# Eight cores, two layers of attention and experts: the head of the kernel reordered, first scores in four pieces

### What is the reference?

```python
def _layernorm(x, eps=1e-05):
    return (x - mean(x)) / sqrt(var(x) + eps)          # over the last axis

def xcond(q, ctx, tau, delta, Wq, bq, Wk, bk, Wv, bv, Wo, bo):   # 16 heads of 8
    qh, kh, vh = heads(q @ Wq.T + bq), heads(ctx @ Wk.T + bk), heads(ctx @ Wv.T + bv)
    scores = einsum('blhe,bshe->bhls', qh, kh) * tau + delta     # both layers: / sqrt(8)
    out = einsum('bhls,bshd->blhd', softmax(scores / sqrt(8)), vh)
    return out @ Wo.T + bo

def ffn(x, Wg, W1, b1, W2, b2):                        # 8 experts of 512, top 2
    g = gates(x @ Wg)                                  # two of eight are not zero
    h = act(x @ W1[e] + b1[e])                         # relu in layer 0, gelu in layer 1
    return sum_e g[e] * (h @ W2[e] + b2[e])

# x: (16, 128, 128), ctx_1024: (16, 128, 128), all float32
x = x + xcond_L0(_layernorm(x), ctx_1024, ...)
x = x + ffn_L0(_layernorm(x), ...)
x = x + xcond_L1(_layernorm(x), ctx_1024, ...)
x = x + ffn_L1(_layernorm(x), ...)
```

### What was edited?

The load of ScalarE's Exp table stands at the head of its order, ahead of the first copy. W_v and the value bias of layer 0 are sent in the same transfer as W_q (192 KB, 64 before), and the transfer with half of the context holds 128 KB (256 before); layer 0's values become one piece for each batch (v0), on a bank each. The first scores fA are four pieces of four matmuls, each with its own reduction for the maxima, in place of two pieces of eight. Batch 1's layer-0 keys (key0:1) stand behind the first sums. The orders of all three engines are new from end to end, and six more fills are in it in all.

```diff
@@ -47,10 +47,11 @@
 
 
 CTX0 = 2 * P
-VALUE0 = CTX0 + T
-X_B1 = VALUE0 + P
-BV0 = X_B1 + P
-N_CTX = BV0 + P
+X_B1 = CTX0 + T
+N_CTX = X_B1 + P
+
+S_QUERY, S_VALUE, S_BV = 0, P, 2 * P
+N_SECOND = S_BV + P
 
 
 L_DELTA = 0
-fill:18,3,0 fill:2,6,1 key0:0 xT1:0,0 value:0 q:0,0,0 q:0,0,1 key0:1 fA:0 fA:1 fT:0 fBq:0 fT:1 fB:0,0 fB:0,1 fB:1,0 fS:0,0 fS:0,1
-fS:0,2 fS:0,3 fS:1,0 xT1:0,1 fS:1,1 fS:1,2 fS:1,3 key1:0 q:0,1,0 fill:3,5,2 wo:0,0 fill:4,5,3 value:1 A:0,1 xT2:0,0 fill:4,6,4
-H:0,0,0,0 lg:0,0 H:0,0,0,1 fill:1,7,5 H:0,0,1,0 mT:0,1,1 mT:0,1,0 Y:0,0,0,0 Y:0,0,0,1 H:0,0,5,0 H:0,0,5,1 B:0,1,0 H:0,0,2,0
-H:0,0,1,1 Y:0,0,1,0 O:0,1,0 O:0,1,1 D:0,1,0 D:0,1,1 H:0,0,3,0 Y:0,0,1,1 H:0,0,3,1 D:0,1,2 H:0,0,4,0 D:0,1,3 Y:0,0,3,0 O:0,1,2
-H:0,0,2,1 O:0,1,3 Y:0,0,3,1 Y:0,0,2,0 H:0,0,4,1 wo:0,1 Y:0,0,2,1 H:0,0,7,0 Y:0,0,5,0 H:0,0,7,1 Y:0,0,4,0 Y:0,0,5,1 H:0,0,6,0 xT2:0,1
...
+fill:15,3,0 fill:2,6,1 key0:0 xT1:0,0 v0:0 fill:2,5,2 q:0,0,1 q:0,0,0 fill:4,7,3 fA:1 fA:0 fA:3 fA:2 v0:1 fill:3,3,4 fT:0 fT:1 fBq:0
+fB:0,0 fB:0,1 fB:1,0 fS:0,0 fS:0,1 fS:0,2 fS:0,3 xT1:0,1 fS:1,0 fS:1,1 fS:1,2 fS:1,3 fill:2,7,5 q:0,1,0 key0:1 fill:1,5,6 wo:0,0
+fill:8,5,7 A:0,1 fill:1,6,8 xT2:0,0 value:1 H:0,0,0,0 key1:0 H:0,0,0,1 H:0,0,5,0 mT:0,1,0 lg:0,0 mT:0,1,1 H:0,0,5,1 H:0,0,1,0
+B:0,1,0 H:0,0,4,0 Y:0,0,0,0 H:0,0,4,1 Y:0,0,0,1 H:0,0,2,0 D:0,1,0 D:0,1,1 D:0,1,2 D:0,1,3 O:0,1,0 O:0,1,1 O:0,1,2 O:0,1,3 H:0,0,3,0
+H:0,0,1,1 wo:0,1 Y:0,0,1,0 H:0,0,6,0 H:0,0,2,1 Y:0,0,1,1 Y:0,0,2,0 H:0,0,7,0 gT:0,0 H:0,0,3,1 xT2:0,1 Y:0,0,2,1 Y:0,0,3,0 lg:0,1
+Y:0,0,3,1 H:0,0,7,1 Y:0,0,4,0 Y:0,0,4,1 Y:0,0,5,0 Y:0,0,5,1 H:0,0,6,1 gb:0,0 H:0,1,0,0 Y:0,0,7,0 Y:0,0,6,0 Y:0,0,7,1 Y:0,0,6,1
...
@@ -99,15 +100,19 @@
 
     kind, at = piece[0], piece[1:]
     if kind == "key0":
-        return (2,) if at[0] else (7,)
+        return (7,)
     if kind == "key1":
         return (7,)
     if kind == "value":
-        return (6,) if at[0] else (0,)
+        return (6,)
+    if kind == "v0":
+        return (1,) if at[0] else (0,)
     if kind == "fill":
         return ()
-    if kind == "fA" or kind == "fB" and at[0]:
-        return tuple(range(4)) if at[0] else tuple(range(4, 8))
+    if kind == "fA":
+        return tuple(range(4)) if at[0] % 2 else tuple(range(4, 8))
+    if kind == "fB" and at[0]:
+        return tuple(range(4))
     if kind == "fB":
         return () if at[1] else (7,)
     if kind == "fBq":
@@ -383,14 +388,18 @@
                         last = pe.matmul(bank_of(piece)[:, place * T:(place + 1) * T], attn_weight(1, f"k{place}"), ctx_t,
                                          start=True, stop=True)
                     last.then_inc(attn_full, 1)
+                elif kind == "v0":
+                    b, = piece[1:]
+                    pe.wait_ge(in_ctx[b], 16)
+                    pe.wait_ge(in_second, 16)
+                    pe.matmul(bank_of(piece)[:, 0:P], ctx_t[:, tokens(b)], attn_weight(0, "v"), start=True, stop=True)\
+                      .then_inc(attn_full, 1)
                 elif kind == "value":
-                    layer = piece[1]
                     pe.wait_ge(in_ctx[0], 16)
                     pe.wait_ge(in_ctx[1], 16)
-                    if layer:
-                        pe.wait_ge(in_attn_w, 16)
+                    pe.wait_ge(in_attn_w, 16)
                     for b in range(NB):
-                        last = pe.matmul(bank_of(piece)[:, tokens(b)], ctx_t[:, tokens(b)], attn_weight(layer, "v"), start=True, stop=True)
+                        last = pe.matmul(bank_of(piece)[:, tokens(b)], ctx_t[:, tokens(b)], attn_weight(1, "v"), start=True, stop=True)
                     last.then_inc(attn_full, 1)
                 elif kind in ("xT1", "xT2"):
                     layer, b = piece[1:]
@@ -405,18 +414,17 @@
                         pe.wait_ge(in_second, 16)
                     pe.matmul(bank_of(piece)[:, 0:P], attn_weight(layer, "q"), xt[:, b, :], start=True, stop=True).then_inc(attn_full, 1)
                 elif kind == "fA":
-                    half, = piece[1:]
-                    for n in range(2):
-                        pe.wait_ge(*read_out(("q", 0, 0, n)) if half else (first_query_step[n], 1))
+                    j, = piece[1:]
+                    pe.wait_ge(*read_out(("q", 0, 0, j - 2)) if j > 1 else (first_query_step[j], 1))
                     pe.wait_ge(*read_out(("key0", 0)))
-                    for j in range(2 * half, 2 * half + 2):
-                        for u in range(HG):
-                            last = pe.matmul(bank[4 * (1 - half) + u][:, columns(j % 2)], q_tile[quadrant(u), 0, j, :],
-                                             k_tile[quadrant(u), 0, HEAD_OF[j], tokens(0)], start=True, stop=True)
+                    for u in range(HG):
+                        last = pe.matmul(bank[4 * (1 - j % 2) + u][:, columns(j // 2)], q_tile[quadrant(u), 0, j, :],
+                                         k_tile[quadrant(u), 0, HEAD_OF[j], tokens(0)], start=True, stop=True)
                     last.then_inc(attn_full, 1)
                 elif kind == "fT":
                     half, = piece[1:]
-                    pe.wait_ge(*read_out(("fA", half)))
+                    for n in range(2):
+                        pe.wait_ge(*read_out(("fA", 2 * half + n)))
                     for n in range(2):
                         last = pe.transpose(bank_of(piece)[:, columns(n)], max_slice(0, 2 * half + n), ident)
                     last.then_inc(attn_full, 1)
@@ -444,7 +452,7 @@
 
                     half, u = piece[1:]
                     if u == 0:
-                        pe.wait_ge(*read_out(("value", 0)))
+                        pe.wait_ge(*read_out(("v0", 0)))
                         pe.wait_ge(den_w_ready, 1)
                     pe.wait_ge(*read_out(("fB", 1, 0) if half else ("fBq", 0), 4 * (1 - half) + u - u % 2))
                     for n in range(2):
@@ -490,7 +498,7 @@
 
                     layer, b, u = piece[1:]
                     if u == 0:
-                        pe.wait_ge(*read_out(("value", layer)))
+                        pe.wait_ge(*read_out(("value", 1) if layer else ("v0", b)))
                     pe.wait_ge(*read_out(("B", layer, b, 0), first_bank(b) + u))
                     for j in range(UNITS):
                         at = (HG * u + j) * VW
@@ order of ACT @@
-            turned(0, 0); keys(0); first_query(0); first_query(2); keys(1); load_table(ACT.Exp, 0); first_maxima_turned()
-            first_exponential(0, 0); first_exponential(0, 2); first_exponential(1, 0); first_exponential(1, 2); turned(0, 1)
-            queries(0, 1); late_keys(); stream(0, 0); hidden_units(0, 0, 0, 0); hidden_units(0, 0, 0, 1); router_exponential(0)
...
+            load_table(ACT.Exp, 2); turned(0, 0); keys(0); first_query(0); first_query(2); first_maxima_turned()
+            first_exponential(0, 0); first_exponential(0, 2); first_exponential(1, 0); first_exponential(1, 2); queries(0, 1)
+            keys(1); stream(0, 0); hidden_units(0, 0, 0, 0); hidden_units(0, 0, 5, 0); router_exponential(0)
+            hidden_units(0, 0, 5, 1); exponential(0, 1, 0); exponential(0, 1, 1); exponential(0, 1, 3); exponential(0, 1, 2)
+            late_keys(); hidden_units(0, 0, 4, 1); hidden_units(0, 0, 3, 0); hidden_units(0, 0, 6, 0); hidden_units(0, 0, 2, 1)
...
@@ functions of DVE @@
-            def values(layer):
-                piece = ("value", layer)
+            def spread(layer, b, source, bv):
+                wide = v_sb[:, layer, b, :].rearrange("p (u z) -> p u z", z=V_STEP)[:, :, 0:UNITS * VW]
+                return dve.tensor_tensor(wide.rearrange("p u (j w) -> p u j w", w=VW)[:, :, :, 0:HD],
+                                         source.rearrange("p (u j e) -> p u j e", u=HG, e=HD),
+                                         bv.rearrange("p (u j e) -> p u j e", u=HG, e=HD), ALU.add)
+
+            def first_values(b):
+                piece = ("v0", b)
                 dve.wait_ge(*full(piece))
                 dve.wait_ge(v_zeros, 1)
-                spread = v_sb[:, layer, :, :].rearrange("p b (u z) -> p b u z", z=V_STEP)[:, :, :, 0:UNITS * VW]
-                if layer:
-                    dve.wait_ge(in_late, 16)
-                bv = late_sb[:, C_BV1:C_BV1 + P] if layer else ctx_sb[:, BV0:BV0 + P]
+                dve.wait_ge(in_second, 16)
+                spread(0, b, bank_of(piece)[:, 0:P], second_sb[:, S_BV:S_BV + P]).then_inc(reading(piece), 1)
+
+            def late_values():
+                piece = ("value", 1)
+                dve.wait_ge(*full(piece))
+                dve.wait_ge(in_late, 16)
                 for b in range(NB):
-                    ins = dve.tensor_tensor(spread[:, b, :, :].rearrange("p u (j w) -> p u j w", w=VW)[:, :, :, 0:HD],
-                                            bank_of(piece)[:, tokens(b)].rearrange("p (u j e) -> p u j e", u=HG, e=HD),
-                                            bv.rearrange("p (u j e) -> p u j e", u=HG, e=HD), ALU.add)
```

(94 more changed lines are left out.)

35 lines of the change are left out of this document (3 added, 32 removed).

### Where does the old version spend its time?

One profiled execution on the slowest core, in us unless ns is written; L12 is line 12 of the kernel. 1 busy time (PEld: TensorE's weight loads), 2 busy tenths in 40 slices (PEclk: granted clock), 3 DMA queues, 4 the chain that ended last, 5 costly groups with the idle time before them and its releaser, 6 DMA issues.

```text
span 104.8 us, 2888 instructions; the slowest of 8 cores (103.7 to 104.8 us)
## 1 busy us (share of the span) xinstructions
PE 98.7 (94%) x1098; PEld 88.6 (84%) x1098; DVE 62.6 (60%) x209; ACT 52.0 (50%) x150; POOL 10.7 (10%) x21
## 2 busy tenths in 40 slices
PE   5996799999999999999899999999999999999991
PEld 4785567779887799999798999988988999999990
DVE  5803954789763677777966376659843844642331
ACT  0028245535364221354382933684789446777540
POOL 7500020020000001020000002530000022300000
PEclk9999999999999999999999999999999999999999
DMA  2999999999997100000000000000000000000000
GB/s 42 182 276 293 320 330 355 303 314 358 334 319 250 39 0 0 6 3 0 0 6 0 0 6 0 3 0 0 0 6 0 0 6 0 0 25 9 0 0 25
DMA packets 3503, 9.99 MB, mean 95 GB/s; under 512 B 401, under 2 KB 1057, under 8 KB 3490
## 3 DMA queue, kind: packets, MB, share of 16 engines
q1 hardware_dynamic: 3328, 9.60, 29.5%
q10 hardware_dynamic: 162, 0.21, 0.6%
HBM read 9.68 MB, written 0.13 MB: 94 GB/s over the span
## 4 chain that ended last, share of the span: by engine, by line
PE 92%; issue 3%; DVE 2%; ACT 1%; ACTq 0%
PE banks L540 30%; PE banks L547 29%; PE banks L364 5%; PE banks L470 3%; PE banks L485 3%; PE banks L508 3%; PE banks L497 3%; PE banks L453 2%; PE banks L406 1%; PE banks L477 1%; PE banks L373 1%; DVE max_cols L771 1%; PE banks L400 1%; PE banks L375 1%; PE banks L517 1%
## 5 line engine op out<-in xcount | busy, mean ns | idle before, releaser
L642 ACT ACTIVATE hidden<-banks,late_sb 128x128 f32<-128x128 f32 x102 | 31.1, 368 | 25.5 <-PE banks L540 25.3
L540 PE MATMUL banks<-xt,w_sb 128*128 128x128 f32 x256 | 38.4, 282 | 0.1
L547 PE MATMUL banks<-w_sb,hidden 128*128 128x128 f32 x256 | 35.8, 278 | 0.0
L540 PEld LDWEIGHTS banks<-xt,w_sb 128*128 128x128 f32 x256 | 32.8, 191 | 1.9 <-issue 0.8
L547 PEld LDWEIGHTS banks<-w_sb,hidden 128*128 128x128 f32 x256 | 31.8, 192 | 1.1 <-issue 0.8
L330 POOL TENSOR_TENSOR rstd<-var_eps,minus_half 128x1 f32<-128x1 f32 x8 | 4.4, 556 | 75.0 <-DVE var_eps L714 75.0
L913 DVE SCALAR_TENSOR_TENSOR ctx_sb<-banks,gates_wide,ctx_sb 128x128 f32<-128x128 f32 x16 | 5.6, 351 | 6.6 <-PE banks L547 5.9
L897 DVE TENSOR_SCALAR hidden<-banks,late_sb 128x128 f32<-128x128 f32 x26 | 7.8, 344 | 2.3 <-PE banks L540 2.2
L913 DVE SCALAR_TENSOR_TENSOR early_sb<-banks,gates_wide,early_sb 128x128 f32<-128x128 f32 x16 | 5.6, 347 | 4.3 <-PE banks L547 3.7
L610 ACT ACTIVATE probs<-banks 128x512 f32<-128x512 f32 x12 | 6.2, 605 | 2.8 <-PE banks L485 2.8
L364 PE MATMUL banks<-warm 128*128 128x256 bf16 x32 | 6.4, 365 | 1.1 <-DVE warm L928 1.1
(11 more groups left out here) (114 smaller groups left out, 110.9 us busy)
## 6 DMA issues: line engine op xcount, KB each, us to landing
w_sb<-experts SPq DMA_DIRECT2D x16, 512.0 KB, 14.2
attn_w_sb<-attn_w SPq DMA_DIRECT2D x1, 384.0 KB, 6.5
late_sb<-late SPq DMA_DIRECT2D x1, 272.0 KB, 5.5
ctx_sb<-ctx_w SPq DMA_DIRECT2D x1, 256.0 KB, 5.3
ctx_sb<-ctx_w ACTq DMA_DIRECT2D x1, 192.0 KB, 2.9
early_sb<-early SPq DMA_DIRECT2D x1, 72.0 KB, 2.5
second_sb<-second SPq DMA_DIRECT2D x1, 64.0 KB, 2.9
out<-early_sb SPq DMA_DIRECT2D x1, 64.0 KB, 1.6
```

The lines of the kernel that those rows point to most:

```text
L540: last = pe.matmul(bank_of(piece)[:, columns(n)], w_sb[:, layer, e, columns(2 * half + n)], xt2[:, b, :], start=True, stop=True)
L547: last = pe.matmul(y_of(layer, b, e), hidden_of(layer, b, e)[:, c, :], w_sb[:, layer, e, FF + c * P:FF + (c + 1) * P], start=c == 0, stop= ...
L642: ins = act.activation(hidden_of(layer, b, e)[:, c, :], bank_of(piece)[:, columns(n)], (ACT.Relu, ACT.Gelu)[layer], bias=late_sb[:, C_B1 + ...
```

### What were the times without the change?

| what | before |
|---|---|
| time, median of 3 runs | 106.75 us (106.48 to 106.76) |
| the profiled execution's own time | 106.61 us |
| its span, slowest core | 104.8 us (cores 103.7 to 104.8) |
| granted TensorE clock, mean | 0.999 to 1.000 on every core |
| TensorE matmul busy | 98.7 us (94%) |
| TensorE weight load busy | 88.6 us (84%) |
| VectorE busy | 62.6 us (60%) |
| ScalarE busy | 52.0 us (50%) |
| GpSimd busy | 10.7 us (10%) |
| share of TensorE in the chain that ended last | 92% |
| "issue" in that chain | 3% |

### Faster or slower?

The kernel now needs 2.9% less time.

| what | before | after |
|---|---|---|
| time, median | 106.73 us (106.48 to 106.76, 4 runs) | 103.63 us (103.33 to 105.27, 4 runs) |
| the profiled execution's own time | 106.61 us | 103.49 us |
| its span, slowest core | 104.8 us | 101.7 us |
| spans of the eight cores | 103.7 to 104.8 us | 100.4 to 101.7 us |

The ratio is 0.9705, with a 95% interval of 0.9673 to 0.9738: 3.1 us less, inside the range of 103.3 to 106.0 us and 0.8 us under the likeliest time of 104.4. (The run of 105.27 us, disturbed on one die, counts in the median and not in the ratio, as does one of 107.12 us among the experiments; without it the median after is 103.49 us.)

The account below looks back on a forecast made before the run. Up to the first hidden units a chain of short steps across TensorE, ScalarE and VectorE bounds; behind it, TensorE's work and switches. -2.2 + 1.1 + 0.3 - 0.5 - 1.1 = -2.4; 106.75 less 2.35 is 104.4 us, range 103.3 to 106.0.

Parts of the forecast that it names:

- The table load: Head: ScalarE's 1.28 us table load, for which every query waits, goes if loaded ahead.
- First scores in four pieces: Head: the maxima begin some 0.7 us sooner; four reductions may cost 0.15 more than the two of 2.36.
- Three fewer fills at the start: Head: fills of 0.22 us each; first keys come forward by up to 0.66, counted as 0.4 us.
- 2.2 was forecast: Head: sum of the steps ahead of the hidden units, about -2.2 us.
- Layer 1's keys: Body: 1.13 us of keys move from a slot with nothing better to behind the first hidden units, +1.1 us.
- The values: Body: values also come behind the first hidden units, partly under the stream's copy, +0.3 us.
- five fewer fills: Body: five fills fall away, -0.5 us.
- The sums: Body: batch 1's layer-0 sums, between expert matmuls before; four pieces put together give back about -1.1 us.
- Other orders: The other new orders: not priceable from rows, kept at about nothing, widening the range.
- the forecast of -0.2 behind the first hidden units: Body terms together: keys +1.1, values +0.3, fills -0.5, sums -1.1 us.
- The rival, 107.2 us: TensorE waits for hidden units behind VectorE; ten new body switches plus 1.4 us moved give 107.2; slower 0.06.

Follow-up runs that it names:

- one of 107.12 us among the experiments: One of four runs of the changed kernel with W_v and layer 0's value bias back in the context's transfer; ratio 0.9837.

### Why was the forecast right in direction and 0.8 us short in size?

**The main cause.** The kernel is 3.1 us faster (106.73 to 103.63) because TensorE's pauses went at two places of about the same worth. Ahead of the first expert matmul, 1.65 us went (22.43 to 20.78 us, mean of eight cores): an Exp table load of 1.28 us no longer stands ahead of the query product, and layer 0's first value piece, split off and with W_v sent in an earlier transfer, no longer makes TensorE wait there in its stead. Behind it 1.63 us went, of which 1.1 by the sum pieces of layer 0, batch 1, which stand together in place of in five places; the rest is the net of work moved in and other pauses gone, told below. With only these sums joined the old kernel took 105.40 us; with only the table load moved it took 105.92; the new kernel with the late table load took 104.80, with W_v back in its old transfer 105.00 (a wide interval; its first expert matmul came 1.04 us later).

**The table load: 1.28 us, as forecast, but not by itself.** The forecast took it off whole. In the old kernel it gave 0.7 us alone, since TensorE then stood up to 1.27 us for the transfer with W_v, ahead of the query product. The prediction left the move of W_v out of its sum; with W_v back in its old transfer the first expert matmul of the new kernel came 1.04 us later, so it is what made the other half arrive. In the new kernel the early table load was worth 1.2 us of time and 1.44 on TensorE. The Trainium skill, ScalarE: Activation LUTs, section What ACT_TABLE_LOAD costs, gives 1283 ns for the load and 1380 ns for a drain with it; the trace agrees with the first (1.28 us), and no second part shows in the 1.2 to 1.4 us that the early load brought.

**First scores in four pieces: -0.55 forecast, about nothing measured.** The forecast let the maxima start 0.7 us sooner and charged 0.15 for four reductions in place of two. In the trace scores and maxima did start 0.8 us sooner (0.58 at the scores, 0.25 from there to the first reduction), the reductions cost 0.26 more, and another 0.57 us was lost, on which the forecast was silent: the banks of the third and fourth pieces are those of the first two, so both turned maxima wait for the last reduction and batch 1's values for the third, where before the first half was turned while the second was being reduced. With two pieces put back and the clock at 1.00 on all cores, the new kernel took 103.63 us, the same within half a per cent. This step of the prediction failed.

**Three fewer fills at the start: -0.4 forecast, -0.23 measured** at the first transposed stream (6.09 to 5.86 us); with the two steps above that makes 1.65 where 2.2 was forecast.

**Layer 1's keys: +1.1 forecast, +0.76 measured.** The forecast took 1.13 us from the matmul row, which overlaps the next piece: in the new trace the next piece's weights load from 0.76 us after the first of the keys' (21.94 to 22.70 us), and in the old one it was 0.75 (18.04 to 18.79). What a piece costs on a full TensorE is the distance between starts in the rows of weight loads.

**The values +0.3, five fewer fills -0.5.** Neither arrived in full: from the second transposed stream to the first hidden units it is 0.71 us in both kernels, with four fills before and the values after in the wait for the copy. Of five fills only one stood on the path, -0.11.

**The sums: -1.1 forecast, -1.1 on TensorE and -1.3 in the time measured** with the sums alone joined in the old kernel. The step held: 1.59 us of pauses at five places, 0.12 us ahead of each and 0.20 behind, became 0.32 at one. (The forecast's own rows give 4 times 0.33, or 1.3, where it wrote 1.1.) But the place matters: joined a few pieces later, they left a wait of 0.44 us for VectorE's hidden units that they used to fill, and gave 0.9 us of time.

**Other orders: 0 forecast, about -0.7 in the trace.** Pauses of at least 0.1 us behind the first hidden units, these sums aside, fell from 3.44 to 2.79 us (mean of eight cores). Of the pauses that went, 0.32 us stood where turned gates split the sums of layer 1, batch 1, which is the same cost as above, and 0.22 ahead of an expert piece that waited for ScalarE. The largest single one is the wait ahead of the scores of layer 1, batch 0, in the weight loads before:

```profile
50.37 1.01 PEld L470 LDWEIGHTS banks<-k_tile,q_tile 32*128 32x128 f32 x32 [0.47 <-issue]
```

and after:

```profile
47.73 0.98 PEld L478 LDWEIGHTS banks<-k_tile,q_tile 32*128 32x128 f32 x32
```

They stand 2.2 and 2.3 us behind their query products, while VectorE writes the query tiles for 1.4 us; the new order has four expert pieces between and the old one three. Keys (+0.76), one fill (-0.11), sums (-1.09) and these pauses (-0.65) make -1.1 of the -1.63 us; the last 0.5 us I did not place. The gain of these orders was read from the traces alone; no run isolates it. This zero, together with the keys, the values and the fills, is where the forecast of -0.2 behind the first hidden units went wrong by 1.4 us; the shortfall of 0.55 ahead of them hid part of it, and the sum came out 0.8 us short. That the errors went against each other is luck, and it made the forecast look closer than its parts.

**The rival, 107.2 us**, wanted ten new switches of 0.2 to 0.3 us behind the first hidden units (on top of 104.4 they give 106.4 to 107.4). There are fewer, not more: the pauses of 0.1 us and more there fell from 5.04 to 3.11 us.

### What carries over to other kernels?

Before a wait is taken off a path at full price, look for what stands behind it in the same queue and is ready only a little earlier: here a transfer had been hidden by the table load, and half of the gain came only when it moved too. On a full TensorE price a piece by the distance between starts of weight loads, and count the places at which pieces of another shape break into a run, since each has its cost (0.32 us of pauses here); when they are gathered, put them where the next piece would wait anyway. A dependence that was split finer gained nothing here, since the pieces share buffers and the first result still waits for the last reader.
